# Output operations and stores by half chunk or by whole chunk, and the number of x buffers, in a gated mixture kernel

### What is the reference?

```python
def _L0_attn_ref(x, ...):                       # here x is the layernormed input
    key, value, query = x @ Wk.T + bk, x @ Wv.T + bv, x @ Wq.T + bq
    key_phase = jnp.tanh(key @ Wkp.T + bkp) * phase_scale
    query_phase = jnp.tanh(query @ Wqp.T + bqp) * phase_scale
    # sums over 64 positions of value*cos and value*sin, read back with the query's phase
    mem_real = jnp.cumsum(chunks(value * jnp.cos(key_phase)), axis=2)
    mem_imag = jnp.cumsum(chunks(value * jnp.sin(key_phase)), axis=2)
    retrieved = (mem_real * jnp.cos(qp) + mem_imag * jnp.sin(qp)) / math.sqrt(dim)
    return x + _layernorm(retrieved, ln_g, ln_b) @ Wo.T + bo

def _L0_ffn_ref(x, expert_weights, hyperplanes):
    # chunks of 128 rows; the mean row of a chunk picks two of 64 experts
    for idx in (e1, e2):
        out = out + jnp.einsum('bcld,bcde->bcle', xr, expert_weights[idx])
    return out * 0.5

xn = _layernorm(x)
x = x + _L0_attn_ref(xn, ...) * _silu(_L0_ffn_ref(xn, expert_weights, hyperplanes))
```

### What was edited?

The first of VectorE's four output operations (x times rstd plus bias) and the last (plus x) run once for both halves of a chunk, over 1024 columns; the two between them stay as they are, 512 columns each. yb grows from 4 KB to 8 KB a partition, two chunks, and serves as the sixteenth landing place of the first stage. A store writes 128 whole rows of 4 KB, 32 in all, issued in the second step of a chunk; before, there were 64 of 128 half rows of 2 KB. The index table of the half rows goes. The x buffers are seven, and a load is for the chunk 7 further on.

```diff
--- before.py
+++ after.py
@@ -21,7 +21,7 @@
 NC = S // 128
 NSTEP = 4 * NT
 NHC = 2 * NC
-NX = 8
+NX = 7
 NXP = 16
 NGRP = NC // 4
 ELAG = 3
...
@@ -107,7 +105,7 @@
         u_b = work[:, 2048:3072]
         w1 = work[:, 3072:4096]
         km = sb("km", [128, D], F32)
-        yb = sb("yb", [128, 2 * 512], F32)
+        yb = sb("yb", [128, 2 * D], F32)
         gb = sb("gb", [128, 2 * 512], F32)
         sq = sb("sq", [128, NJ * 128], BF16)
         bo_b = sb("bo_b", [128, D], F32)
...
@@ -241,7 +237,7 @@
         row2 = [retT[w][0:2, :].bitcast(F32) for w in range(2)]
         xp = [xb[k][:] for k in range(NX)] \
             + [W["wv"][:, q * 2048:(q + 1) * 2048].bitcast(F32) for q in range(4)] \
-            + [xnT[k][:].bitcast(F32) for k in range(3)] + [km[:]]
+            + [xnT[k][:].bitcast(F32) for k in range(3)] + [km[:]] + [yb[:, D:2 * D]]
 
         def wkp_sb(j, a, b):
             return ew[j // 4][:, (j % 4) * D + a:(j % 4) * D + b]
...
@@ -348,12 +343,12 @@
                     element_offset=0, bounds_check=bc_reg,
                     oob_is_err=False).then_inc(d_ew[home(hc, x)], 16)
 
-            def store(hc):
-                b = hc % 2
+            def store(c):
+                b = c % 2
                 g.indirect_dma_start(
-                    out=out_rows, out_offset=IndirectOffsetOnAxis(oi[:, hc:hc + 1], 0),
-                    in_=yb[:, b * 512:b * 512 + 512], in_offset=None,
-                    element_offset=0, bounds_check=or_reg,
+                    out=out_h, out_offset=IndirectOffsetOnAxis(xi[:, c:c + 1], 0),
+                    in_=yb[:, b * D:b * D + D], in_offset=None,
+                    element_offset=0, bounds_check=xr_reg,
                     oob_is_err=False).then_inc(d_out[b], 16)
 
             g.wait_ge(v_xi, 1)
@@ -380,10 +375,10 @@
                     own.tell(g.tensor_tensor(out=rs[:, c:c + 1], in0=stt_c[:, 4:5],
                                              in1=mhalf[:, 0:1], op=ALU.pow), g_rs, c + 1)
                 hc = n - OLAG
-                if 0 <= hc < NHC:
-                    g.wait_ge(v_out, hc + 1)
-                    store(hc)
-                    if hc % 2 == 1 and hc // 2 + NX < NC:
+                if 0 <= hc < NHC and hc % 2 == 1:
+                    g.wait_ge(v_out, hc // 2 + 1)
+                    store(hc // 2)
+                    if hc // 2 + NX < NC:
                         load_x(hc // 2 + NX)
                 hc = n - 1
                 if 2 <= hc < NHC:
@@ -391,8 +386,8 @@
                     gather(hc, 0)
                     if hc + 2 < NHC:
                         gather(hc + 2, 1)
-            g.wait_ge(d_out[0], 16 * (NHC // 2))
-            g.wait_ge(d_out[1], 16 * (NHC // 2))
+            g.wait_ge(d_out[0], 16 * (NC // 2))
+            g.wait_ge(d_out[1], 16 * (NC // 2))
 
         def tensor_program(t):
             def transposes(G):
...
@@ -1055,15 +1045,16 @@
 
                 hc = n - OLAG
                 if 0 <= hc < NHC:
-                    c, k, b = hc // 2, hc % 2, hc % 2
-                    y = yb[:, b * 512:b * 512 + 512]
-                    xs = xb[c % NX][:, k * 512:k * 512 + 512]
-                    v.wait_ge(d_x[c % NX], 16 * (c // NX + 1))
-                    if hc >= 2:
-                        v.wait_ge(d_out[b], 16 * (hc // 2))
-                    at_y = own.inc(v.scalar_tensor_tensor(
-                        out=y, in0=xs, scalar=rstd[:, c:c + 1],
-                        in1=bo_b[:, k * 512:k * 512 + 512], op0=ALU.mult, op1=ALU.add))
+                    c, k = hc // 2, hc % 2
+                    yc = yb[:, (c % 2) * D:(c % 2) * D + D]
+                    y = yc[:, k * 512:k * 512 + 512]
+                    if k == 0:
+                        v.wait_ge(d_x[c % NX], 16 * (c // NX + 1))
+                        if c >= 2:
+                            v.wait_ge(d_out[c % 2], 16 * (c // 2))
+                        at_y = own.inc(v.scalar_tensor_tensor(
+                            out=yc, in0=xb[c % NX][:], scalar=rstd[:, c:c + 1],
+                            in1=bo_b[:], op0=ALU.mult, op1=ALU.add))
                     v.wait_ge(p_O, hc + 1)
                     v.wait_ge(g_rs, c + 1)
                     own.wait_for(at_y)
@@ -1073,11 +1064,13 @@
                     v.wait_ge(a_silu, hc + 1)
                     v.wait_ge(v_att, hc + 1)
                     own.tell(v.scalar_tensor_tensor(out=y, in0=y, scalar=nmurs[:, c:c + 1],
-                                                    in1=gb[:, b * 512:b * 512 + 512],
+                                                    in1=gb[:, k * 512:k * 512 + 512],
                                                     op0=ALU.add, op1=ALU.mult),
                              v_sg, hc + 1)
-                    v.wait_ge(v_sg, hc + 1)
-                    own.tell(v.tensor_tensor(out=y, in0=y, in1=xs, op=ALU.add), v_out, hc + 1)
+                    if k == 1:
+                        v.wait_ge(v_sg, hc + 1)
+                        own.tell(v.tensor_tensor(out=yc, in0=yc, in1=xb[c % NX][:],
+                                                 op=ALU.add), v_out, c + 1)
 
         blk.sync(sync_program)
         blk.gpsimd(gpsimd_program)
```

More of the change, by code:

```diff
@@ L35 @@
 C_BK, C_BQ, C_BV, C_BKP, C_BQP, C_PS, C_G, C_B = range(8)
-T_POW, T_REV, T_LANE, T_OUT, T_IOTA, T_N = 0, 6, 12, 14, 16, 48
+T_POW, T_REV, T_LANE, T_IOTA, T_N = 0, 6, 12, 14, 46
 class Own:
@@ L76, in build_program @@
     ew_h = nc.dram_tensor("ew", [64 * 2 * 128, NJ * 512], F32, kind="ExternalInput").ap()
-    out_rows = out_h.rearrange("s (k d) -> (s k) d", k=2)
     ident_h = nc.inline_tensor(np.eye(128, dtype=np.float32), "identf")
@@ L85, in build_program @@
         tab_np[:, T_LANE + k] = np.arange(128) + 128 * k
-        tab_np[:, T_OUT + k] = 2 * np.arange(128) + k
     tab_np[:, T_IOTA:T_IOTA + NC] = np.arange(NC)
@@ L140, in build_program @@
         xi = sb("xi", [128, NC], I32)
-        oi = sb("oi", [128, 2 * NC], I32)
         stt_c = sb("stat_c", [128, 8], F32)
@@ L234, in build_program @@
         xr_reg = nc.alloc_register(mybir.EngineType.Pool, "xrreg")
-        or_reg = nc.alloc_register(mybir.EngineType.Pool, "orreg")
         wk_sb = W["wcq"]
@@ L291, in gpsimd_program @@
             g.reg_mov(xr_reg, S - 1)
-            g.reg_mov(or_reg, 2 * S - 1)
             for j in range(NJ):
@@ L798, in vector_program @@
             own.tell(v.tensor_copy(out=Hs[:, 6:12], in_=T_ps[:, 0:6]), v_Hs, 1)
-            wo_acc(yb[:], C_G, v_accg)
+            wo_acc(yb[:, 0:D], C_G, v_accg)
             wo_acc(gb[:], C_B, v_accb)
@@ L969, in vector_program @@
             own.tell(i, v_eidx, 1)
[L970 to L974, removed]
             own.wait()
```

### What did one profiled run look like?

How to read it: one execution, slowest core, us unless ns; L and a number is a source line. 1 busy time by engine, 2 the same in 40 slices (tenths; PEclk the granted TensorE clock), 3 DMA queues, 4 the chain that set the end, 5 groups by cost and what they waited for, 6 DMA issues and landing times.

```text
span 1034.8 us, 17660 instructions; the slowest of 8 cores (1014.7 to 1034.8 us)
## 1 busy us (share of the span) xinstructions
PE 840.4 (81%) x5900; PEld 529.7 (51%) x5900; DVE 741.3 (72%) x993; ACT 625.0 (60%) x913; POOL 367.3 (35%) x307
## 2 busy tenths in 40 slices
PE   0876856777998899988888788999899998889963
PEld 0332322554665566665555565666566665556621
DVE  2937557166878687887777777888778887768863
ACT  0121212678776777786676677777777777666720
POOL 3011212301544354453444334544444444224421
PEclk9997878788999999999999999999999999989987
DMA  8999743974899989699899987989989899997990
GB/s 237 208 246 275 186 72 93 181 157 82 162 184 201 184 161 180 129 170 186 174 175 186 192 178 134 195 146 176 208 156 204 158 193 187 175 189 130 173 221 37
DMA packets 36600, 177.98 MB, mean 172 GB/s; under 512 B 7712, under 2 KB 7840, under 8 KB 22304
## 3 DMA queue, kind: packets, MB, share of 16 engines
q0 software_dynamic: 31184, 159.41, 82.0%
q1 hardware_dynamic: 5328, 17.45, 5.2%
HBM read 327.83 MB, written 16.78 MB: 333 GB/s over the span
## 4 chain that ended last, share of the span: by engine, by line
PE 41%; DMA 20%; issue 12%; ACT 11%; DVE 11%; POOL 3%; ACTq 0%; DVEq 0%; POOLq 0%
PE E_ps L579 17%; DMA ew<-ew,eidx 16%; PE K_ps L560 8%; PE Q_ps L560 7%; ACT work L672 5%; ACT work L662 2%; DMA ew<-wqp 2%; DVE bst L719 2%; ACT gb L686 2%; DMA ew<-wo 1%; ACT km L678 1%; POOL xb L337 1%; PE T_ps L404 1%; PE O_ps L520 1%; PE Q_ps L438 1%
## 5 line engine op out<-in xcount | busy, mean ns | idle before, releaser
L579 PE MATMUL E_ps<-ew,xnT 128*128 128x512 bf16 x1024 | 248.5, 399 | 94.8 <-ACT gb L686 45.2
L345 POOL DMA_INDIRECT ew<-ew,eidx x128 | 200.8, 1569 | 97.7 <-PE E_ps L579 64.0
L579 PEld LDWEIGHTS E_ps<-ew,xnT 128*128 128x128 bf16 x1024 | 99.9, 101 | 230.1 <-issue 133.8
L353 POOL DMA_INDIRECT out<-yb,oi x64 | 67.2, 1050 | 384.1 <-DVE yb L1080 355.7
L1052 DVE SCALAR_TENSOR_TENSOR work<-km,work 128x1024 f32<-128x1024 f32 x64 | 78.4, 1225 | 123.9 <-ACT km L678 123.4
L1017 DVE TENSOR_TENSOR_SCAN work<-mask,work 128x1024 f32<-128x1024 bf16 x64 | 147.1, 2298 | 4.4
L662 ACT ACTIVATE work<-K_ps,bcol 128x256 f32<-128x256 f32 x128 | 53.8, 471 | 138.4 <-PE K_ps L560 124.5
L560 PE MATMUL Q_ps<-xnT,wcq_sb 128*128 128x256 bf16 x1024 | 127.2, 279 | 0.0
L560 PE MATMUL K_ps<-xnT,wck_sb 128*128 128x256 bf16 x1024 | 123.8, 275 | 2.4 <-ACT xnT L603 2.2
L560 PE MATMUL V_ps<-xnT,wv_sb 128*128 128x256 bf16 x1024 | 122.8, 273 | 0.0
L520 PE MATMUL O_ps<-wo_sb,retT 128*128 128x512 bf16 x512 | 120.9, 379 | 1.2 <-DVE yb L1070 1.2
(11 more groups left out here) (174 smaller groups left out, 986.9 us busy)
## 6 DMA issues: line engine op xcount, KB each, us to landing
xb<-x SPq DMA_DIRECT2D x16, 512.0 KB, 9.8
ew<-wo POOLq DMA_DIRECT2D x8, 512.0 KB, 11.1
wv_sb<-x SPq DMA_DIRECT2D x8, 512.0 KB, 14.9
xnT<-x SPq DMA_DIRECT2D x6, 512.0 KB, 22.4
ew<-wkp POOLq DMA_DIRECT2D x2, 1024.0 KB, 22.7
wcq_sb<-wk POOLq DMA_DIRECT2D x4, 512.0 KB, 33.4
ew<-wqp POOLq DMA_DIRECT2D x2, 1024.0 KB, 17.5
work<-wq POOLq DMA_DIRECT2D x4, 512.0 KB, 17.3
```

The lines of the kernel that those rows point to most:

```text
L345: g.indirect_dma_start(out=ew[home(hc, x)][:], out_offset=None, in_=ew_h, in_offset=IndirectOffsetOnAxis(eidx[:, q:q + 1], 0), element_off ...
L579: i = t.matmul(E_ps[:, :], xnT_of(hc // 4, j, h), ew[home(hc, x)][:, j * 512:(j + 1) * 512], start=(x == 0 and j == 0), stop=(x == 1 and j ...
```

### How fast was the old version?

| | |
|---|---|
| median of 3 executions | 1033.44 us (1032.03 to 1074.05) |
| the profiled execution's own time | 1036.38 us |
| its span, core 1, the slowest | 1034.8 us (all cores: 1014.7 to 1034.8) |
| granted TensorE clock, core 1 | 0.941 |
| PE, DVE, ACT, POOL busy | 81%, 72%, 60%, 35% |
| moved by the DMA engines, core 1 | 177.98 MB, mean 172 GB/s |
| DMA software queue | 31184 packets, 159.41 MB, 82.0% of 16 engines |
| chain that ended last | PE 41%, DMA 20% (ew from the experts 16%), ACT 11%, DVE 11% |
| DVE scalar_tensor_tensor, 128x1024, L1052 | x64, mean 1225 ns |
| DVE tensor_tensor, 128x1024, L1025 | x64, mean 1226 ns |

### Did it help?

New time over old: 0.9898, so faster.

| | before | after |
|---|---|---|
| median of 4 executions each | 1035.24 us | 1023.16 us (1021.78 to 1026.21) |
| ratio after to before, 95% interval | | 0.9898 [0.9854, 0.9941] |
| span, slowest core | 1034.8 us | 1020.2 us |
| span, mean of the 8 cores | 1021.3 us | 1012.3 us |
| TensorE waiting for expert weights, mean of the 8 cores | 34.8 us, 13.0 times | 25.4 us, 9.5 times |

The change makes the kernel 1.0% faster: clear of the noise, and within 2%. One of the four executions before, 1074.05 us, ran in a slower state that executions of several kernels here fall into at times, and the ratios leave such executions out (the median of the other three is 1033.44 us).

The account below looks back on a forecast made before the run. The loop was taken as bound by a ring of TensorE and ScalarE, plus TensorE's waits for expert weights. First steps -8, second steps +2, tail +2 summed to -4 us: 1029 us, range 1017 to 1041.

Parts of the forecast that it names:

- VectorE's savings fall into its slack: 0 us: In the loop, two shortened VectorE operations save 13 us over 32 chunks, all falling into VectorE's slack: about 0 us.
- First steps' gathers go out 1.3 us earlier, worth 8 us on a third of the waits, those in first steps: In GpSimd's queue, first steps lose the store ahead of the gathers: 6 of 18 stalls, -1.3 us each, -8 us.
- The doubled store ahead of second steps' gathers costs 2 us in sum: In second steps, 256 KB more delays gathers 1.5 us, mostly paid back: 12 stalls, +0.2 us each, +2 us.
- Half of the store's descriptors go, so the DMA engines have less to do: In the DMA engines, half of the store's descriptors go, so total work shrinks a little; no time was given.
- The tail grows by 2 us: At the kernel's end, 0.5 us more of VectorE and about 1.5 us more of store: +2 us.
- The x loads, two steps closer to their use, cost nothing: With seven x buffers, loads stay queued before the same step's gather, for which ScalarE waits earlier through silu: 0 us.
- The strongest way to a slower time, second steps' gathers held up by 1.5 us each: Full hold-up in half or more of 32 chunks: 24 us, giving 1057 us; slower by over 2% had chance 0.05.

### Why the prediction came out as it did

The kernel became faster by 1.0% (ratio to before 0.9898 [0.9854, 0.9941]), some 10 us, to 1023.16 us. The main cause is the order in which GpSimd issues transfers. A chunk of 128 rows takes two steps, one for each half. With one store a chunk in place of two, the gathers of expert weights in a chunk's first step are no longer queued behind a store. They start 0.8 us after the expert product that frees their buffer, where they started 2.3 us after it, and TensorE's waits for expert weights fall from 34.8 to 25.4 us a core. Shown two ways: with the changed kernel left whole and only those gathers held until about their old moment (start 2.8 us, last one out at 6.5 us, before 2.3 and 6.4) the gain was gone (ratio 1.0027 [1.0004, 1.0051]), and with only the order turned in the kernel before, on the change's buffers (seven of x, and a yb of 8 KB), two thirds of it were there (0.9931 [0.9898, 0.9963]). The buffers alone gave no gain that can be told from zero (0.998 [0.9947, 1.0013]), though the waits in that trace were 31.1 us a core.

The forecast was 1029 us, a gain of 4 us, with 1017 to 1041 as its range, which also holds no change at all. The time lies in the range and the direction holds, but the gain measured is some 10 us, and it came by way of second steps, where the forecast had put a loss.

- *VectorE's savings fall into its slack: 0 us.* Held, as far as the runs can tell. Its work fell by about 12 us a core, yet the changed kernel with its gathers held kept those savings and was no faster than before. The steps did not shorten by them either: median intervals of all steps 11.73, 12.13, 12.13, 11.73 us in turn before, 11.73, 12.30, 12.13, 11.73 after.
- *First steps' gathers go out 1.3 us earlier, worth 8 us on a third of the waits, those in first steps.* The earlier issue held, its size was low and its place wrong. The first gather starts 1.4 us earlier on average (2.27 to 0.84), but the second is out 2.3 us earlier (6.37 to 4.10). The store had also pushed the first gather into VectorE's scan, during which an issue takes 2.5 us in place of 1.0: that gather's issue took 2.7 us before and 1.1 after. But TensorE's waits in first steps, 9.5 us a core before and 4.7 after, were already 5.1 with the change's buffers alone, and 4.0 with the gathers held late. The earlier gathers are not shown to have moved more than a small part of that fall; why the buffers' trace has less than the one before is open.
- *The doubled store ahead of second steps' gathers costs 2 us in sum.* This is the step that failed, in sign. TensorE's waits in second steps were 25.3 us a core before and 20.6 after: they fell by 4.7 us. That is where the order acts. They were 26.0 us with the buffers alone and 20.8 with the order turned on top of them; they were 31.5 us with the changed kernel's first-step gathers held and 20.6 without the hold, while second steps' own gathers were out 6.5 to 6.8 us after the product in all four. The forecast charged the 256 KB more that stand ahead of the gather and let the earlier gather before it only "mostly" pay that back. What fits the numbers is that the queue hands lateness on to the next gather, so that an issue is to be priced over the run of transfers behind it, not in its own step.
- *Half of the store's descriptors go, so the DMA engines have less to do.* The traces record packets, not descriptors, and of these 14464 of 2 to 8 KB before and after. What went are 512 packets under 512 B. The engines' busy time fell from 876.6 to 869.1 us, mean of the cores, but that is not the gain: with the changed kernel's gathers put first in every step it was 876.7 us again, in the fastest kernel of all (ratio 0.9821).
- *The tail grows by 2 us.* It did not: from the start of the last expert product to the span's end it was 23.4 us before and 21.9 after, mean of the cores; with the buffers alone it was 21.7.
- *The x loads, two steps closer to their use, cost nothing.* Held: the buffers of the change alone gave 0.998 [0.9947, 1.0013], and TensorE's wait for the normed x was 14.0 us a core before and 14.6 after.
- *The strongest way to a slower time, second steps' gathers held up by 1.5 us each.* It did not come in the changed kernel, whose second steps issue as before. It exists: with the whole-row store split in two, second steps' gathers went out 1.3 to 1.6 us later, and the time rose from a ratio of 0.9898 to 0.997 [0.9938, 1.0003].

Still open: what separates the kernel with the order alone (0.9931) from the changed one (0.9898). The intervals overlap, so the rest of the gain is not assigned, to VectorE's shorter work, to the merged store or to chance. The trace of the order alone shows steps with row statistics 0.1 to 0.25 us longer by the median, and TensorE waiting 59.3 us a core for ScalarE's gb in place of 54.2; no run isolated that. Open too is how much of the merged store's worth is its issue and how much its transfer.

This bears on one rule of the Trainium skill, page "DMA: Bandwidth & Descriptors", section "Rules for kernel authors": issue a DMA early, compute, and wait on its semaphore late. The trace agrees, and shows the rule at work where the DMA engines are already busy 94% of the time between 300 and 980 us (core 1): with gathers earlier by 1.4 us in half the steps, the change brought 1.0%.

### What carries over to other kernels?

Where one engine issues all transfers in order, put first what the limiting engine will wait for, and last what nobody waits for soon; here that, with no work taken away, brought the changed kernel from a ratio of 0.9898 to 0.9821. When a change removes an issue, look at what stood behind it in the queue before counting the bytes and descriptors it saves. And undo the suspected moment alone, by holding it with a wait on some event that comes at the old time: it leaves everything else of the change in place and answers in one run.

### What did the runs show of the hardware?

GpSimd's issue of an indirect transfer takes 1.0 us, but 2.5 us on average when it starts while VectorE runs its scan (128x1024, 2.29 us): 494 such issues between 260 and 990 us in the eight traces of the kernel before, and they end 0.82 us after the scan does (median). Issues that start during VectorE's tensor_tensor of 128x1024 take 1.09 us. In the timeline of core 1 after the change, an issue that starts during the scan and one that starts during the tensor_tensor behind it:

```profile
620.68 2.29 DVE L1007 TENSOR_TENSOR_SCAN work<-mask,work 128x1024 f32<-128x1024 bf16 x1
...
621.05 2.75 POOL L332 DMA_INDIRECT xb<-x,xi  x1 [0.27 <-issue]
...
623.08 1.23 DVE L1015 TENSOR_TENSOR work<-work 128x1024 f32<-128x1024 f32 x1
...
624.08 1.11 POOL L340 DMA_INDIRECT ew<-ew,eidx  x1 [0.27 <-issue]
```

The Trainium skill, page "SBUF — State Buffer", sections "SBUF: two separate sides" and "Who interferes with whom", has VectorE and GpSimd share a port pair under an exclusive lock, so that GpSimd cannot write the descriptors of a DMA while VectorE runs an operation in a mode that takes both ports, such as a copy; a tensor_tensor with both inputs in SBUF takes the pair's read interface alone. The trace agrees on tensor_tensor, with 1.09 us. The scan's delay is measured, 2.5 us in place of 1.0; that it is this lock was not tested by a run.

Stores of 128 rows of 2 KB and stores of 128 rows of 4 KB are recorded in packets of the same size, 4096 B: 64 of the first or 32 of the second leave the number between 2 and 8 KB at 14464, and all of these are of 4096 B.
